# Block products for the first pass of a recurrence's gates, on eight cores

**Profiler page.** One profiled execution on the slowest core, in us unless ns is written; L12 is line 12 of the kernel. 1 busy time (PEld: TensorE's weight loads), 2 busy tenths in 40 slices (PEclk: granted clock), 3 DMA queues, 4 the chain that ended last, 5 costly groups with the idle time before them and its releaser, 6 DMA issues.

```text
span 3672.9 us, 45541 instructions; the slowest of 8 cores (3661.3 to 3672.9 us)
## 1 busy us (share of the span) xinstructions
PE 3592.4 (98%) x16680; PEld 1570.4 (43%) x17016; DVE 1994.8 (54%) x2808; ACT 677.7 (18%) x775; POOL 312.3 (9%) x589
## 2 busy tenths in 40 slices
PE   7999999999999999999999999999999999999998
PEld 3444444444444444444444444444444444444443
DVE  3534345334433475566656656566566565665655
ACT  2344443444410211010100100101001010010011
POOL 1000000000000000010111010110110011000100
PEclk9999999999999999999999999999999999999999
DMA  7555444444478154654565455545644556445543
GB/s 122 94 90 97 79 70 81 79 73 78 75 167 133 32 115 71 106 83 76 99 123 91 84 120 93 112 90 100 126 83 80 122 100 126 81 89 121 94 78 123
DMA packets 103607, 354.17 MB, mean 96 GB/s; under 512 B 11616, under 2 KB 12896, under 8 KB 100192
## 3 DMA queue, kind: packets, MB, share of 16 engines
q0 software_dynamic: 82448, 296.39, 46.6%
q1 hardware_dynamic: 20944, 54.85, 5.1%
HBM read 633.92 MB, written 13.63 MB: 176 GB/s over the span
## 4 chain that ended last, share of the span: by engine, by line
PE 94%; DMA 3%; issue 1%; DVE 1%; ACT 0%; SPq 0%; POOL 0%; DVEq 0%; ACTq 0%; POOLq 0%
PE P L492 36%; PE P L616 20%; PE P L423 19%; PE P L380 9%; PE P L451 4%; PE P L715 2%; DMA BIG<-bo 1%; PE P L702 1%; PE P L632 1%; DMA BIG<-xt 1%; PE P L592 1%; PE P L573 1%; DMA BIG<-wstream 1%; PE P L624 1%; PE P L475 0%
## 5 line engine op out<-in xcount | busy, mean ns | idle before, releaser
L492 PE MATMUL P<-BIG 128*128 128x512 bf16 x6030 | 1355.6, 379 | 16.4 <-DVE BIG L1012 3.3
L492 PEld LDWEIGHTS P<-BIG 128*128 128x128 bf16 x6160 | 587.2, 98 | 737.8 <-issue 56.2
L616 PE MATMUL P<-BIG 128*128 128x512 bf16 x3437 | 786.5, 379 | 5.2 <-issue 0.8
L423 PE MATMUL P<-BIG 128*128 128x512 bf16 x3136 | 687.6, 379 | 3.4
L616 PEld LDWEIGHTS P<-BIG 128*128 128x128 bf16 x3520 | 338.4, 98 | 416.8 <-issue 18.7
L423 PEld LDWEIGHTS P<-BIG 128*128 128x128 bf16 x3200 | 313.1, 98 | 377.5
L380 PE MATMUL P<-BIG 128*128 128x512 bf16 x1882 | 419.3, 383 | 30.0 <-DMA BIG<-wstream 18.5
L323 POOL DMA_DIRECT2D BIG<-wstream x340 | 180.8, 539 | 2168.7 <-PE P L577 1014.7
L1102 DVE SCALAR_TENSOR_TENSOR YS<-P,STT,YS 128x512 f32<-128x512 f32 x256 | 180.3, 746 | 255.8 <-PE P L632 255.6
L380 PEld LDWEIGHTS P<-BIG 128*128 128x128 bf16 x1920 | 188.8, 99 | 259.6 <-issue 37.3
L894 DVE TENSOR_TENSOR YS<-YS 128x1024 f32<-128x1024 f32 x40 | 49.0, 1226 | 370.0 <-ACT YS L775 370.0
(11 more groups left out here) (141 smaller groups left out, 2371.6 us busy)
## 6 DMA issues: line engine op xcount, KB each, us to landing
BIG<-wstream POOLq DMA_DIRECT2D x368, 512.0 KB, 6.9
BIG<-wstream POOLq DMA_DIRECT2D x80, 640.0 KB, 6.8
BIG<-x1t SPq DMA_DIRECT2D x56, 512.0 KB, 22.1
BIG<-wstream POOLq DMA_DIRECT2D x40, 384.0 KB, 9.2
BIG<-wstream POOLq DMA_DIRECT2D x8, 1280.0 KB, 19.1
BIG<-xt POOLq DMA_DIRECT2D x8, 1024.0 KB, 15.2
YS<-xtok SPq DMA_DIRECT2D x8, 1024.0 KB, 26.8
out<-YS SPq DMA_DIRECT2D x8, 1024.0 KB, 4.9
```

The costliest lines, as they stand in the source:

```text
L423: mm = e.matmul(pb[:, h * H2:(h + 1) * H2], RING[:, b + k * 128:b + k * 128 + 128], UH[:, k * TW + h * H2:k * TW + (h + 1) * H2], start=(k ...
L492: mm = e.matmul(bank, w[:, k * 128:(k + 1) * 128], x[:, k * stride:k * stride + H2], start=(start and k == 0), stop=(stop and k == 7))
L616: mm = e.matmul(pb, self.bg(O_GH + k * TW + t * 128, 128), self.fslot(n)[:, (k - DK[j][0]) * H2:(k - DK[j][0] + 1) * H2], start=(k == 0), ...
```

**Starting point.**

| | before |
|---|---|
| median of three runs | 3673.86 us |
| profiled execution, its own time | 3674.43 us |
| span of its slowest core | 3672.9 us |
| PE busy | 3592.4 us (98%) |
| VectorE busy | 1994.8 us (54%) |
| ScalarE busy | 677.7 us (18%) |
| PE's share of the chain that ended last | 94% |
| granted TensorE clock, by core | 0.996 to 0.997 |

**Computes.**

```python
def _rg_lru(u, Wa, ba, Wi, bi, lam):
    r = jax.nn.sigmoid(jnp.einsum('bsh,hk->bsk', u, Wa) + ba)
    i = jax.nn.sigmoid(jnp.einsum('bsh,hk->bsk', u, Wi) + bi)
    log_a = -C_RGLRU * jax.nn.softplus(-lam) * r
    a = jnp.exp(log_a)
    beta = jnp.sqrt(jnp.maximum(1.0 - jnp.exp(2.0 * log_a), 1e-12))
    drive = beta * (i * u)
    # scan over the sequence: h = a_t * h + d_t
...
left = jax.nn.gelu(jnp.einsum('bsd,dh->bsh', x, Wl) + bl)
r_in = jnp.einsum('bsd,dh->bsh', x, Wr) + br
conv = ...                      # 4 taps, per channel
right = _rg_lru(conv, Wa, ba, Wi, bi, lam)
return jnp.einsum('bsh,ho->bso', left * right, Wo) + bo
```

**Modification.** In pass 0 the product of a channel tile's two weight groups with 1024 tokens is cut into a 2 by 2 block form: rows 0-9 and 10-19 of the contraction, Wa and Wi, first and second 512 tokens. Seven block products of 10 matmuls are made in place of eight (70 matmuls per tile). VectorE makes four differences of the activations once (`rec_t_ops`, ten blocks of 512 columns each), during convolution tiles 10 to 19, and four sums of the weights per tile (`rec_s_ops`, 1280 columns each); those of tile 0 are made after convolution tile 18. VectorE then adds the products up (seven additions of 512 columns) and ScalarE copies one. The square of `a` becomes a second Exp of ScalarE. Pass 1 keeps its form, with its code moved to functions of its own.

```diff
+                if p == 0:
+                    rec += [("Wa%d" % ci, "rM2", ci + 1), ("Wi%d" % ci, "rM4", ci + 1)]
+                else:
+                    rec += [("Wa%d" % ci, "pA", 2 * ci + 1), ("Wi%d" % ci, "pA", 2 * ci + 2)]
...
+                if sem == "rM2":
+                    e.wait_ge(S["dRS"], 4 * cnt)
...
+    def rec_blk(self, e, bank, w, x, stride):
+        for k in range(KQ):
+            mm = e.matmul(bank, w[:, k * 128:(k + 1) * 128], x[:, k * stride:k * stride + H2],
+                          start=(k == 0), stop=(k == KQ - 1))
+        return mm
+
+    def rec_m3(self, e, n):
+        S = self.S
+        e.wait_ge(S["rC22"], n + 1)
+        e.wait_ge(S["dRS"], 4 * n + 4)
+        self.rec_blk(e, self.quad_banks(n)[3], self.rec_sw(n, 2), self.UH[:, KQ * TW + H2:], TW).then_inc(S["rM3"], 1)
+
+    def rec_quads_pe(self, e, rec_piece):
+        S, UH, RING = self.S, self.UH, self.RING
+        b11, b21 = UH, UH[:, KQ * TW:]
+        for n in range(KH):
+            a, b, c, d = self.quad_banks(n)
+            if n == 0:
+                wa = rec_piece()
+                e.wait_ge(S["aR"], 18)
+                e.wait_ge(S["dU"], KQ)
+                wa = RING[:, wa:wa + 2560]
+                self.rec_blk(e, a, wa, b11, TW).then_inc(S["rM1"], 1)
+                wi = rec_piece()
+                wi = RING[:, wi:wi + 2560]
+                w1 = rec_piece()
+                e.wait_ge(S["aR"], 20)
+                wa1 = RING[:, w1:w1 + 2560]
+                self.rec_blk(e, self.quad_banks(1)[0], wa1, b11, TW).then_inc(S["rM1"], 1)
+                e.wait_ge(S["aRN"], 1)
+                for k in range(KQ):
+                    e.wait_ge(S["dU"], KQ + 1 + k)
+                    mm = e.matmul(a, wa[:, 1280 + k * 128:1408 + k * 128], b21[:, k * TW:k * TW + H2],
+                                  start=(k == 0), stop=(k == KQ - 1))
+                mm.then_inc(S["rM2"], 1)
+            elif n == 1:
+                wa = wa1
+                wi = rec_piece()
+                wi = RING[:, wi:wi + 2560]
+            else:
+                wa = rec_piece()
+                wa = RING[:, wa:wa + 2560]
+                e.wait_ge(S["aSG"], 4 * (n - 1))
+                self.rec_blk(e, a, wa, b11, TW).then_inc(S["rM1"], 1)
+                wi = rec_piece()
+                wi = RING[:, wi:wi + 2560]
+                e.wait_ge(S["rU2"], n - 1)
+            e.wait_ge(S["dRS"], 4 * n + 2)
+            if n == 0:
+                e.wait_ge(S["dRT"], 40)
+            self.rec_blk(e, b, self.rec_sw(n, 1), self.rec_t(1), H2).then_inc(S["rM6"], 1)
+            if n > 0:
+                self.rec_m3(e, n - 1)
+            e.wait_ge(S["dRS"], 4 * n + 3)
+            self.rec_blk(e, c, wi, self.rec_t(2), H2).then_inc(S["rM7"], 1)
+            if n > 0:
+                e.wait_ge(S["aRN"], n + 1)
+                self.rec_blk(e, a, wa[:, 1280:], b21, TW).then_inc(S["rM2"], 1)
+            if n >= 2:
+                e.wait_ge(S["rC12"], n - 1)
+            self.rec_blk(e, d, self.rec_sw(n, 0), self.rec_t(0), H2).then_inc(S["rM5"], 1)
+            e.wait_ge(S["rV"], n + 1)
+            self.rec_blk(e, c, wi[:, 1280:], self.rec_t(3), H2).then_inc(S["rM4"], 1)
+        self.rec_m3(e, KH - 1)
+
...
+            if p == 0:
+                for n in range(KH + 1):
+                    if n < KH:
+                        e.wait_ge(S["rM1"], n + 1)
+                        if n > 0:
+                            e.wait_ge(S["rC11"], n)
+                        e.activation(YS[:, Y_SN:Y_SN + H2], self.quad_banks(n)[0], AF.Copy).then_inc(S["aRN"], 1)
+                    if n > 0:
+                        self.rec_post_act(e, n - 1)
...
+    def rec_post_act(self, e, q):
+        S, YS, VEC = self.S, self.YS, self.VEC
+        a, _, c, _ = self.quad_banks(q)
+        sl = (q % 2) * TW
+        A_, I_, E_ = Y_A + sl, Y_I + sl, Y_E2 + sl
+        ba, bi = VEC[:, 40 + q:41 + q], VEC[:, 60 + q:61 + q]
+        if q >= 2:
+            e.wait_ge(S["dSC"], q - 1)
+        e.wait_ge(S["rC11"], q + 1)
+        e.activation(YS[:, A_:A_ + H2], a, AF.Sigmoid, bias=ba, scale=1.0).then_inc(S["aSG"], 1)
+        e.wait_ge(S["rC21"], q + 1)
+        e.activation(YS[:, I_:I_ + H2], c, AF.Sigmoid, bias=bi, scale=1.0).then_inc(S["aSG"], 1)
+        e.wait_ge(S["rC22"], q + 1)
+        e.activation(YS[:, I_ + H2:I_ + TW], self.rec_v(q), AF.Sigmoid, bias=bi, scale=1.0).then_inc(S["aSG"], 1)
+        e.wait_ge(S["rC12"], q + 1)
+        e.activation(YS[:, A_ + H2:A_ + TW], self.rec_u(q), AF.Sigmoid, bias=ba, scale=1.0).then_inc(S["aSG"], 1)
+        e.wait_ge(S["aSG"], 4 * q + 4)
+        e.activation(YS[:, E_:E_ + TW], YS[:, A_:A_ + TW], AF.Exp, scale=VEC[:, 236 + q:237 + q]).then_inc(S["aE0"], 1)
+        e.wait_ge(S["aE0"], q + 1)
+        e.activation(YS[:, A_:A_ + TW], YS[:, A_:A_ + TW], AF.Exp, scale=VEC[:, 216 + q:217 + q]).then_inc(S["aA"], 1)
+        e.wait_ge(S["dB2"], q + 1)
+        e.activation(YS[:, E_:E_ + TW], YS[:, E_:E_ + TW], AF.Ln, scale=-1.0).then_inc(S["aBE"], 1)
+        e.wait_ge(S["aBE"], 2 * q + 1)
+        e.activation(YS[:, E_:E_ + TW], YS[:, E_:E_ + TW], AF.Exp, scale=0.5).then_inc(S["aBE"], 1)
+
...
+                if p == 0 and ci >= KQ:
+                    e.wait_ge(S["dU"], ci + 1)
+                    self.rec_t_ops(e, ci - KQ)
+                if p == 0 and ci == 18:
+                    self.rec_s_ops(e, 0, (0, 1, 2, 3))
...
+            if p == 0:
+                for n in range(KH + 1):
+                    self.rec_quad_dve(e, n, nxt)
+            else:
+                for ci in range(KH):
+                    self.rec_full_dve(e, ci, nxt)
...
+    def rec_t_ops(self, e, j):
+        S, UH = self.S, self.UH
+        k = j + KQ
+        b11, b12 = UH[:, j * TW:j * TW + H2], UH[:, j * TW + H2:(j + 1) * TW]
+        b21, b22 = UH[:, k * TW:k * TW + H2], UH[:, k * TW + H2:(k + 1) * TW]
+        t1, t2, t3, t4 = (self.rec_t(q)[:, j * H2:(j + 1) * H2] for q in range(4))
+        e.tensor_sub(t1, b12, b11).then_inc(S["dRT"], 1)
+        e.wait_ge(S["dRT"], 4 * j + 1)
+        e.tensor_sub(t2, b22, t1).then_inc(S["dRT"], 1)
+        e.tensor_sub(t3, b22, b12).then_inc(S["dRT"], 1)
+        e.wait_ge(S["dRT"], 4 * j + 2)
+        e.tensor_sub(t4, b21, t2).then_inc(S["dRT"], 1)
+
+    def rec_s_ops(self, e, n, parts):
+        S = self.S
+        na, ni = KH + 2 * n, KH + 2 * n + 1
+        wa = self.RING[:, (na % RN) * RSLOT:(na % RN) * RSLOT + 2560]
+        wi = self.RING[:, (ni % RN) * RSLOT:(ni % RN) * RSLOT + 2560]
+        a11, a12, a21, a22 = wa[:, 0:1280], wa[:, 1280:2560], wi[:, 0:1280], wi[:, 1280:2560]
+        s1, s2, s4 = (self.rec_sw(n, q) for q in range(3))
+        if 0 in parts:
+            e.wait_ge(S["RG%d" % (na % RN)], 16 * (na // RN + 1))
+            e.wait_ge(S["RG%d" % (ni % RN)], 16 * (ni // RN + 1))
+            e.tensor_add(s1, a21, a22).then_inc(S["dRS"], 1)
+        if 1 in parts:
+            e.wait_ge(S["dRS"], 4 * n + 1)
+            e.tensor_sub(s2, s1, a11).then_inc(S["dRS"], 1)
+        if 2 in parts:
+            e.tensor_sub(a21, a11, a21).then_inc(S["dRS"], 1)
+        if 3 in parts:
+            e.wait_ge(S["dRS"], 4 * n + 2)
+            e.tensor_sub(s4, a12, s2).then_inc(S["dRS"], 1)
+
+    def rec_quad_dve(self, e, n, nxt):
+        S, YS, UH, HST = self.S, self.YS, self.UH, self.HST
+        q = n - 1
+        sl = (q % 2) * TW
+        A_, I_, E_ = Y_A + sl, Y_I + sl, Y_E2 + sl
+        more = n < KH - 1
+        SN = YS[:, Y_SN:Y_SN + H2]
+        if n < KH:
+            a, b, c, d = self.quad_banks(n)
+            U, V = self.rec_u(n), self.rec_v(n)
+            e.wait_ge(S["aRN"], n + 1)
+            e.wait_ge(S["rM6"], n + 1)
+            if n >= 2:
+                e.wait_ge(S["aSG"], 4 * (n - 1))
+            e.tensor_add(U, b, SN).then_inc(S["rU2"], 1)
+            if more:
+                self.rec_s_ops(e, n + 1, (0, 1))
+        if n > 0:
+            e.wait_ge(S["rM3"], q + 1)
+            e.wait_ge(S["rW"], q + 1)
+            e.tensor_add(self.rec_u(q), self.quad_banks(q)[3], self.rec_u(q)).then_inc(S["rC12"], 1)
+        if n < KH:
+            if more:
+                self.rec_s_ops(e, n + 1, (2,))
+            e.wait_ge(S["rM7"], n + 1)
+            e.wait_ge(S["rU2"], n + 1)
+            e.tensor_add(V, c, U).then_inc(S["rV"], 1)
+            if more:
+                self.rec_s_ops(e, n + 1, (3,))
+        if n > 0:
+            e.wait_ge(S["aSG"], 4 * q + 4)
+            nxt(e.tensor_mul(YS[:, I_:I_ + TW], YS[:, I_:I_ + TW], UH[:, q * TW:(q + 1) * TW]))
+            e.wait_ge(S["aE0"], q + 1)
+            e.tensor_scalar(YS[:, E_:E_ + TW], YS[:, E_:E_ + TW], 1.0, -1e-12,
+                            ALU.subtract, ALU.min).then_inc(S["dB2"], 1)
+        if n < KH:
+            e.wait_ge(S["rM2"], n + 1)
+            e.tensor_add(a, a, SN).then_inc(S["rC11"], 1)
+            e.wait_ge(S["rM5"], n + 1)
+            e.wait_ge(S["rV"], n + 1)
```

(121 more changed lines are left out.)

**Outcome.** Faster: a run takes 0.66% less time than it did.

The kernel takes 3647.93 us (median of five runs). The ratio to the kernel before is 0.9934, 95% interval 0.992 to 0.9948: 24 us faster, between 19 and 29. This is less than 2%, and it is clear of noise. The medians differ by 3673.14 - 3647.93 = 25.2 us. In some executions of any of these kernels the cores of one die, or of both, show a lower granted clock and take several per cent longer (one of the five here, 3890.6 us); ratios and traces are taken from undisturbed executions, or from the cores of an undisturbed die.

A forecast was written before the change was run, and what follows sets the result against it. The prediction took TensorE to bound the kernel where the change acts. Its terms, -43 + 7 + 6 + 1.5 = about -29 us, gave 3645 us, in a range of 3630 to 3668.

The forecast's parts named there:

- matmuls removed: Gates of pass 0: one product of ten matmuls fewer in each of 20 tiles, 200 x 0.215 = 43 us removed.
- blocks that wait on each other in each tile: Gate tiles of pass 0: seven-product form priced at the experts' 0.220 us a matmul, 1,400 x 0.005 = 7 us given back.
- hand-over: first product with differences, start late by: Start of the pass 0 gates: VectorE's late sums and differences hold the third product and first with differences, some 6 us.
- stop before the last product, start to start: End of the pass 0 gates: the last product waits for VectorE alone, 1 to 2 us, 1.5 in the sum.
- moved the last convolution tile back by about 2.5 us: End of the convolution: tile 0's sums, put ahead on VectorE, delay the last convolution tile by about 2.5 us.
- VectorE's pace: Gate tiles of pass 0: VectorE needs 14.4 us at most against TensorE's 15.1, so it keeps pace, barely.
- The way to a slower kernel: Gate tiles: VectorE waits for a weight piece 4 us later; tile 18.4 us, kernel about 3705 us; chance 0.03.

**Why the prediction was right in its sum and wrong in two terms.**

The main cause of the outcome: 200 matmuls of 0.2158 us left a stage that TensorE bounds, 43.2 us, and 16.9 us of that were lost, nearly all at the two ends of the stage: 14.8 us at the hand-over from the convolution to the gates, where TensorE waited for VectorE, which ran late with the new differences and sums, and 1.9 us before the last product. The stage became 26.3 us shorter (345.3 to 319.0 us on one core), the kernel 25.2 us (3673.14 to 3647.93 us, ratio 0.9934, interval 0.992 to 0.9948).

| term, us | predicted | measured |
|---|---|---|
| matmuls removed | -43 | -43.2 |
| blocks that wait on each other in each tile | +7 | 0 |
| hand-over: first product with differences, start late by | +6 | +14.8 |
| stop before the last product, start to start | +1.5 | +1.9 |
| small waits not assigned | not named | +0.2 |
| sum | -28.5, given as about -29 | -26.3 in the stage |

**The matmuls removed.** The prediction took each removed matmul at the full price, since TensorE has no idle time in this stage. This was right. With one of the seven products made twice in 18 tiles, the stage grew by 38.8 us, which is 180 x 0.2158.

**The time inside the tiles: wrong.** The prediction took 0.220 us a matmul in the experts, against 0.215 in the gates, for blocks that wait on each other, and charged 7 us. The new tiles showed 15.10 us for 70 matmuls, 0.2157 each, and no stop. The step read a mean from the busy time of a line, and busy time holds no waits; those stand in the idle column. A matmul is shown with 379 ns though the next one starts 216 ns after it, so ten in a row show 2.32 us and the next block starts 2.16 us after the first. Each change from one line to another counts such a tail of 0.16 us twice, and the experts' code changes lines often. Where it doesn't, in one expert of the kernel before, 608 matmuls of the same block form ran from 1508.58 to 1639.81 us, 0.2158 each: the experts' blocks don't wait on each other there either. How much of the 0.005 us the tails make in all was not summed up.

**The hand-over: the right place, mis-sized.** The prediction charged 6 us for the four weight sums and the last differences ahead of the matmuls that need them. It cost 14.8 us. The step that failed is the one that moved the last convolution tile back by about 2.5 us: it ran 11.8 us late. The prediction looked only at this last tile and left out the tiles before it. There, from tile 10 on, the differences stood before a copy that ScalarE waits for, while VectorE in its turn waits 1.56 us for ScalarE; a convolution tile took 7.7 us in place of 6.9, and by tile 18 the work was 7.9 us late. The sums and the differences behind that tile added 3.9 us. ScalarE, in order, also held its copy of the first product behind the last tile's work; this set how TensorE's waiting was divided, but not its end, which is VectorE's last difference.

With the differences and sums left out, TensorE's stops there fell from 11.15 to 1.32 us and the stage by 13.4 us, to 305.6. With all of the work kept, but the differences made while VectorE would wait for ScalarE, and the sums on both sides of the last tile, the stops fell to 4.25 us and the stage by 8.6 us, and the kernel took 0.9912 of the time before (0.9893 to 0.9932).

**The slower clock: not named, and nearly free here.** Some products between the stops ran at the slower clock, 3.0 us more on one core. The prediction had no term for it. It changed nothing on six of the eight cores, since the product that needs differences began 21.3 us after the stage did at either clock; on two cores it came behind the last stop and made the stage 1.6 us longer.

**VectorE's pace: right.** The prediction had at most 14.4 us of VectorE work in a tile of 15.1 us and called that barely enough. The trace shows about 1.4 us of wait a tile on VectorE, and inside the tiles TensorE never stops. With four more operations, 3.2 us a tile, the tile took 17.0 us and the kernel 1.0025 of the time before (1.001 to 1.004): the room was 15.1 + 3.2 - 17.0 = 1.3 us.

**The way to a slower kernel** needed weights that land 4 us late. They landed in 6.4 us (median), 6.8 before, and no tile waited for them. So this way was not taken; no run made the weights late.

The two errors lean against each other: 7 us too much inside the tiles, and 8.8 + 0.4 + 0.2 = 9.4 us too little at the ends. That the total was met (3645 predicted, 3648 measured) owes as much to this luck as to the reading of the stage.

**What to carry to other kernels.**

A product removed from a stage that one engine bounds is worth its full time, but look first at the two ends of the stage: work for the next stage that is put into this one lands in some engine's order. Put it where that engine already waits, not ahead of something that another engine waits for; here the place alone was worth 8.6 us of the stage, where 43 had been removed. And take the price of a pipelined operation from the distance of two starts, not from a line's busy time over its count.

**What the runs showed of the hardware.**

Behind a short stop TensorE can run at the slower clock. Behind stops of 2.88 and 6.56 us ten matmuls took about 3.9 us in place of 2.32, with a granted clock of 0.59 and 0.68 in that stretch; on core 4 a stop of 3.13 us was followed by ten at full speed, one of 8.12 us by ten in 4.50 us at 0.50. With the differences moved, a stop of 2.90 us and one of 1.35 us behind it, with a single matmul between them, also ended in ten matmuls of 3.98 us. With one product made twice, ten matmuls behind a stop of 2.90 us ran at full speed on one core. So the length of the last stop alone doesn't tell the clock. And whether the slower clock costs time depends on what comes next: between two waits for the same late engine it cost nothing, behind the last of them it cost 1.6 us.

VectorE's additions of 1280 bf16 columns took 0.82 us, while 1024 columns of f32 took 1.22. The Trainium skill, "VectorE: DVE Perf Modes", section "The perf-mode tier table (the rule you actually need)", gives `tensor_tensor` double rate for bf16 in SBUF and single rate for fp32; the trace agrees, with 0.64 ns a column against 1.19.
